# One exponential per channel block in two state-space stages: the decay arguments, the drive terms and the gate products are moved between engines

### Which function is being tuned?

```python
xr = x @ W_in.T
x_ssm, res = (xr[..., :inner], xr[..., inner:])
...
x_conv = jax.nn.silu(jnp.transpose(xc, (0, 2, 1)) + conv_b)
delta = jax.nn.softplus(x_conv)
A = -jnp.exp(A_log)
A_d = jnp.exp(delta[..., None] * A)
Bx = x_conv * x_conv

def step(h, inp):
    a_t, bx_t, c_t = inp
    h = a_t * h + bx_t[..., None]
    y = c_t * jnp.sum(h, axis=-1)
    return (h, y)
...
y = y_ssm * jax.nn.silu(res) + D * x_conv
return y @ W_out.T
```

```python
dA = jnp.exp(delta[..., None] * A)
dBx = delta[..., None] * B[:, :, None, :] * xc[..., None]

def step(h, inp):
    dA_t, dBx_t, C_t, x_t = inp
    h = dA_t * h + dBx_t
    y = jnp.einsum('bdn,bn->bd', h, C_t) + D * x_t
    return (h, y)
...
return y * jax.nn.silu(z) @ W_out
```

### What was edited?

In both stages VectorE now writes the whole argument of a block's exponential, delta times exp(A_log), as one product over 2048 elements (`rate`), and ScalarE turns it into decays with one activation of scale -1. The negation of the rates and the zeroing of the first steps ahead of the scans are gone; VectorE zeroes them in each block behind the exponential. In l0a ScalarE now copies u over the 16 states into a drive tile, and the scan is one of 2048 elements for each block; in l2a GpSimd forms the drive terms. The products for the gate and the skip are moved from ahead of the scans to behind the sums, and `py` is first copied to `y`. The memset of the pad stands ahead of the norm.

```diff
--- before.py
+++ after.py
@@ -2533,7 +2533,6 @@
     link(dve.tensor_scalar(delta[:, :, :], src, 0.0, None, ALU.max))
     dve.wait_ge(S.sem("log1p"), 1)
     link(dve.tensor_tensor(delta[:, :, :], delta[:, :, :], mag[:, :, :], ALU.add))
-    dve.sem_inc(S.sem("delta"), 1)
 
 
 def softplus_scalar(act, S, mag):
@@ -2560,8 +2559,7 @@
         xc, sx, gate = S.sb("xc", [P, IC, P]), S.sb("sx", [P, IC, P]), S.sb("gate", [P, IC, P])
         mag, delta, u = S.sb("mag", [P, IC, P]), S.sb("delta", [P, IC, P]), S.sb("u", [P, IC, P])
         decay = [S.sb(f"decay{b}", [P, STATES, P]) for b in range(IC)]
-        drive = [S.sb(f"drive{b}", [P, STATES, P]) for b in range(2 if selective else 0)]
-        skip = S.sb("skip", [P, IC, P])
+        drive = [S.sb(f"drive{b}", [P, STATES, P]) for b in range(2)]
         state = [S.sb(f"state{b}", [P, STATES, P]) for b in range(2)]
         y = S.sb("y", [P, IC, P])
         if selective:
@@ -2594,12 +2592,9 @@
             @block.vector
             def _(dve):
                 link = Link(dve, S.sem("dve_link"))
+                link(dve.memset(pad[:, :, :], 0.0))
                 norm_vector(dve, link, S, "n", R.x[:, :], xn[:, :], nw)
                 turn_vector(dve, S, "n", xT, pt)
-                link(dve.memset(pad[:, :, :], 0.0))
-                for c in range(IC):
-                    dve.memset(decay[c][:, :, 0:1], 0.0)
-                dve.sem_inc(S.sem("starts"), 1)
                 dve.wait_ge(S.sem("loads"), loads.total)
                 dve.wait_ge(S.sem("in_proj"), 1)
                 link(dve.tensor_copy(pad[:, :, TAPS - 1:], pi[:, :].rearrange("p (c t) -> p c t", c=IC)))
@@ -2616,49 +2611,52 @@
                 else:
                     softplus_vector(dve, link, S, xc[:, :, :], mag, delta)
                     link(dve.tensor_tensor(u[:, :, :], xc[:, :, :], xc[:, :, :], ALU.mult))
-                flat = lambda ap: ap[:, :, :].rearrange("p n t -> p (n t)")
-                wide = lambda ap: ap.unsqueeze(1).broadcast_to([P, STATES, P])
+                dve.wait_ge(S.sem("minus_a"), 1)
+
+                def rate(c):
+                    dve.tensor_tensor(decay[c][:, :, :],
+                                      delta[:, c, :].unsqueeze(1).broadcast_to([P, STATES, P]),
+                                      alog[:, c, :].unsqueeze(2).broadcast_to([P, STATES, P]),
+                                      ALU.mult).then_inc(S.sem("rate"), 1)
+
+                dve.sem_inc(S.sem("u"), 1)
+                rate(0)
+                rate(1)
+                if selective:
+                    dve.wait_ge(S.sem("bc"), 16)
+                for c in range(IC):
+                    b = c % 2
+                    dve.wait_ge(S.sem("decay"), c + 1)
+
+
+                    link(dve.memset(decay[c][:, :, 0:1], 0.0))
+                    flat = lambda ap: ap[:, :, :].rearrange("p n t -> p (n t)")
+                    dve.wait_ge(S.sem("drive"), c + 1)
+                    if c >= 2:
+                        dve.wait_ge(S.sem("summed"), c - 1)
+                    link(dve.tensor_tensor_scan(flat(state[b]), flat(decay[c]), flat(drive[b]), 0.0, ALU.mult,
+                                                ALU.add))
+                    if selective:
+                        link(dve.tensor_tensor(state[b][:, :, :], state[b][:, :, :], bc[:, STATES:, :], ALU.mult))
+                    dve.sem_inc(S.sem("state"), 1)
+                    if c + 2 < IC:
+                        rate(c + 2)
+                dve.wait_ge(S.sem("summed"), IC)
+                link(dve.tensor_copy(y[:, :, :], py[:, :].rearrange("p (c t) -> p c t", c=IC)))
                 dve.wait_ge(S.sem("gate"), 1)
                 link(dve.tensor_tensor(gate[:, :, :], gate[:, :, :], pg[:, :].rearrange("p (c t) -> p c t", c=IC),
                                        ALU.mult))
-                for c in range(IC):
-                    dve.tensor_scalar(skip[:, c, :], xc[:, c, :], dskip[:, c:c + 1], None, ALU.mult)
                 if selective:
-                    dve.wait_ge(S.sem("bc"), 16)
-                else:
-                    link(dve.tensor_tensor(gate[:, :, :], gate[:, :, :], xc[:, :, :], ALU.mult))
-
-                def driven(c):
-                    link(dve.tensor_tensor(drive[c % 2][:, :, :], wide(u[:, c, :]), bc[:, 0:STATES, :], ALU.mult))
-
-                if selective:
-                    driven(0)
-                for c in range(IC):
-                    b = c % 2
-                    if selective and c + 1 < IC:
-                        driven(c + 1)
-                    if c >= 2:
-                        dve.wait_ge(S.sem("summed"), c - 1)
-                    if selective:
-                        dve.wait_ge(S.sem("decay"), STATES * (c + 1))
-                        link(dve.tensor_tensor_scan(flat(state[b]), flat(decay[c]), flat(drive[b]), 0.0, ALU.mult,
-                                                    ALU.add))
-                        link(dve.tensor_tensor(state[b][:, :, :], state[b][:, :, :], bc[:, STATES:, :], ALU.mult))
-                    else:
-                        for n in range(STATES):
-                            dve.wait_ge(S.sem("decay"), STATES * c + n + 1)
-                            last = dve.tensor_tensor_scan(state[b][:, n, :], decay[c][:, n, :], u[:, c, :], 0.0,
-                                                          ALU.mult, ALU.add)
-                        link(last)
-                    dve.sem_inc(S.sem("state"), 1)
-                dve.wait_ge(S.sem("summed"), IC)
-                sums = py[:, :].rearrange("p (c t) -> p c t", c=IC)
-                if selective:
-                    link(dve.tensor_tensor(y[:, :, :], sums, skip[:, :, :], ALU.add))
+                    for c in range(IC):
+                        link(dve.scalar_tensor_tensor(y[:, c, :], xc[:, c, :], dskip[:, c:c + 1], y[:, c, :],
+                                                      ALU.mult, ALU.add))
                     link(dve.tensor_tensor(y[:, :, :], y[:, :, :], gate[:, :, :], ALU.mult))
                 else:
-                    link(dve.tensor_tensor(y[:, :, :], sums, gate[:, :, :], ALU.mult))
-                    link(dve.tensor_tensor(y[:, :, :], y[:, :, :], skip[:, :, :], ALU.add))
+                    link(dve.tensor_tensor(y[:, :, :], y[:, :, :], xc[:, :, :], ALU.mult))
+                    link(dve.tensor_tensor(y[:, :, :], y[:, :, :], gate[:, :, :], ALU.mult))
+                    for c in range(IC):
+                        link(dve.scalar_tensor_tensor(y[:, c, :], xc[:, c, :], dskip[:, c:c + 1], y[:, c, :],
+                                                      ALU.mult, ALU.add))
                 dve.sem_inc(S.sem("y"), 1)
                 dve.wait_ge(S.sem("out_proj"), 1)
                 dve.tensor_tensor(R.x[:, :], R.x[:, :], po[:, 0:DIM], ALU.add)
@@ -2672,17 +2670,19 @@
                 act.wait_ge(S.sem("conv"), 1)
                 act.activation(sx[:, :, :], xc[:, :, :], ACT.Sigmoid).then_inc(S.sem("sigmoid"), 1)
                 act.wait_ge(S.sem("loads"), loads.total)
-                act.activation(alog[:, :, :], alog[:, :, :], ACT.Exp).then_inc(S.sem("a"), 1)
-                act.wait_ge(S.sem("a"), 1)
-                act.activation(alog[:, :, :], alog[:, :, :], ACT.Copy, scale=-1.0).then_inc(S.sem("a"), 1)
+                act.activation(alog[:, :, :], alog[:, :, :], ACT.Exp).then_inc(S.sem("minus_a"), 1)
                 softplus_scalar(act, S, mag)
-                act.wait_ge(S.sem("starts"), 1)
-                act.wait_ge(S.sem("a"), 2)
-                act.wait_ge(S.sem("delta"), 1)
+                if not selective:
+                    act.wait_ge(S.sem("u"), 1)
                 for c in range(IC):
-                    for n in range(STATES):
-                        act.activation(decay[c][:, n, 1:], delta[:, c, 1:], ACT.Exp, scale=alog[:, c, n:n + 1]).then_inc(
-                            S.sem("decay"), 1)
+                    if not selective:
+                        if c >= 2:
+                            act.wait_ge(S.sem("state"), c - 1)
+                        act.activation(drive[c % 2][:, :, :], u[:, c, :].unsqueeze(1).broadcast_to([P, STATES, P]),
+                                       ACT.Copy).then_inc(S.sem("drive"), 1)
+                    act.wait_ge(S.sem("rate"), c + 1)
+                    act.activation(decay[c][:, :, :], decay[c][:, :, :], ACT.Exp, scale=-1.0).then_inc(
+                        S.sem("decay"), 1)
 
             @block.tensor
             def _(pe):
@@ -2718,6 +2718,17 @@
                 for c in range(IC):
                     last = pe.matmul(po[:, 0:DIM], y[:, c, :], w_out[:, c, :], start=(c == 0), stop=(c == IC - 1))
                 last.then_inc(S.sem("out_proj"), 1)
+
+            if selective:
+                @block.gpsimd
+                def _(pool):
+                    pool.wait_ge(S.sem("u"), 1)
+                    pool.wait_ge(S.sem("bc"), 16)
+                    for c in range(IC):
```

(4 more changed lines are left out.)

### What does the profiler show before the change?

One profiled execution on the slowest core, in us unless ns is written; L12 is line 12 of the kernel. 1 busy time (PEld: TensorE's weight loads), 2 busy tenths in 40 slices (PEclk: granted clock), 3 DMA queues, 4 the chain that ended last, 5 costly groups with the idle time before them and its releaser, 6 DMA issues. The chain is left out here.

```text
span 2841.2 us, 59206 instructions
## 1 busy us (share of the span) xinstructions
PE 2372.3 (83%) x22114; PEld 1473.6 (52%) x22114; DVE 1839.3 (65%) x3061; ACT 1230.6 (43%) x1989; POOL 490.4 (17%) x282
## 2 busy tenths in 40 slices
PE   3399997999996576999994778999997458999978
PEld 3344433666664463666663734665555334555547
DVE  7566666888886516666643148777775667777721
ACT  2145554333332444777773213333331335555542
POOL 0045552000000000000000015555663000000000
PEclk6699998999998796999996889999998678999989
DMA  7467785566662265767650613222221136767626
GB/s 235 163 230 245 251 271 177 150 172 178 174 180 83 78 223 143 172 153 169 156 119 25 223 58 109 105 102 90 90 90 39 55 91 146 160 153 161 149 59 238
DMA packets 255634, 416.39 MB, mean 147 GB/s; under 512 B 32177, under 2 KB 216854, under 8 KB 255354
## 3 DMA queue, kind: packets, MB, share of 16 engines
q1 hardware_dynamic: 255482, 414.17, 50.7%
HBM read 323.26 MB, written 90.85 MB: 146 GB/s over the span
## 5 line engine op out<-in xcount | busy, mean ns | idle before, releaser
L2284 PE MATMUL l2x_kf<-l2x_w,l2x_nin 128*128 128x512 f32 x784 | 342.6, 597 | 6.7 <-DMA l2x_nin<-scratch_nT 6.6
L1479 DVE CUSTOM_DVE_ANT_0 l1x_junk<-l1x_pm,l1x_mrow,l1x_top 128x896 bf16<-128x896 f32 x224 | 247.1, 1148 | 117.0 <-PE l1x_pm L1633 105.7
L1479 DVE CUSTOM_DVE_ANT_0 l3x_junk<-l3x_pm,l3x_mrow,l3x_top 128x896 bf16<-128x896 f32 x224 | 246.0, 1148 | 88.8 <-PE l3x_pm L1633 88.3
L1561 ACT ACTIVATE l1x_prob<-l1x_ring,l1x_mask_col 128x512 f32<-128x512 f32 x392 | 247.8, 684 | 114.8 <-PE l1x_ring L1653 113.6
L1564 ACT ACTIVATE l3x_prob<-l3x_ring 128x512 f32<-128x512 f32 x392 | 213.0, 595 | 161.6 <-PE l3x_ring L1657 161.6
L2284 PEld LDWEIGHTS l2x_kf<-l2x_w,l2x_nin 128*128 128x128 f32 x784 | 148.9, 191 | 192.1 <-issue 189.6
L2266 ACT ACTIVATE l2x_fsq<-l2x_f 128x1024 f32<-128x1024 f32 x98 | 103.6, 1057 | 288.2 <-DVE l2x_f L2231 288.2
L1050 ACT ACTIVATE l0x_att_pt<-l0x_att_pt 128x1024 f32<-128x1024 f32 x99 | 104.7, 1058 | 261.7 <-DVE l0x_att_pt L989 261.7
L2330 POOL TENSOR_TENSOR l2x_gk<-l2x_f,l2x_ks 128x1024 f32<-128x1024 f32 x98 | 182.3, 1896 | 160.3 <-DVEq L2256 160.3
L1094 PE MATMUL l0x_att_pv<-l0x_wv,l0x_att_vin 128*128 128x512 f32 x392 | 194.4, 618 | 1.3 <-DVE l0x_att_tops L977 1.3
L2231 DVE TENSOR_TENSOR l2x_f<-l2x_kf,l2x_bias 128x1024 f32<-128x1024 f32 x98 | 120.0, 1225 | 88.2 <-PE l2x_kf L2284 76.3
(11 more groups left out here) (689 smaller groups left out, 4699.1 us busy)
## 6 DMA issues: line engine op xcount, KB each, us to landing
l1x_kt<-scratch_KS SPq DMA_DIRECT2D x84, 448.0 KB, 9.2
l3x_kt<-scratch_KS SPq DMA_DIRECT2D x84, 448.0 KB, 9.0
scratch_KT<-l0x_max_kf SPq DMA_DIRECT2D x28, 896.0 KB, 6.8
l0x_att_kt<-scratch_KT SPq DMA_DIRECT2D x56, 448.0 KB, 7.6
scratch_KS<-l0x_side_kp SPq DMA_DIRECT2D x14, 1344.0 KB, 13.7
scratch_KS<-l2x_side_kp SPq DMA_DIRECT2D x14, 1344.0 KB, 6.0
l0f_w<-L_ffn_exp_w SPq DMA_DIRECT2D x16, 1024.0 KB, 6.3
l1f_w<-L_ffn_W SPq DMA_DIRECT2D x16, 1024.0 KB, 6.2
```

Of the source, the lines that this page charges most:

```text
L1479: dve.tensor_tensor_reduce(junk[x % 2][:, :, :], pm[x % 2][:, :, 0:SPLIT], mrow[b][:, :].rearrange("p (s k) -> p s k", s=2), 1.0, top[1 - ...
L1561: ins = act.activation(into, scores, ACT.Exp, bias=R.mask_col[:, bass.ds(m * TILES + n // 4, 1)])
L2284: last = pe.matmul(pf[u][:, n, :], nin[b][:, c, t * P:(t + 1) * P], w[:, c, n * BANK:(n + 1) * BANK], start=(c == 0), stop=(c == DC - 1))
```

### What were the times without the change?

| | before |
|---|---|
| median of 3 runs | 2847.47 us (2843.44 to 2849.36) |
| the profiled execution's own time | 2843.44 us |
| its span in the profile | 2841.2 us |
| VectorE busy | 1839.3 us (65%) |
| TensorE matmul busy | 2372.3 us (83%) |
| ScalarE busy | 1230.6 us (43%) |
| GpSimd busy | 490.4 us (17%) |
| stage l0a | about 911.7 to 965.0 us of the span |
| stage l2a | about 2219.1 to 2294.2 us of the span |

### Faster or slower?

The edit cost 1.0% of the run time.

| | before | after |
|---|---|---|
| median | 2847.12 us (4 runs) | 2874.88 us (4 runs) |
| ratio, 95% interval | | 1.0101 (1.0087 to 1.0115) |
| span of the profiled execution | 2841.2 us | 2870.2 us |
| VectorE busy | 1839.3 us | 1862.6 us |
| ScalarE busy | 1230.6 us | 1215.3 us |

The kernel became 1% slower, 28 us where 10.5 had been forecast. The two stages account for it: +10.5 us in l0a and +20.3 in l2a, the rest of the span changed by -1.8 us, so that the spans differ by 29.0.

A forecast was written before the change was run, and what follows sets the result against it. VectorE was taken to set the end of the two scan stages. l0a's +8.4 us (+5.5 to the scans' end, +2.9 tail) and l2a's +2.3 made about +10.5 us: 2858 us, range 2851 to 2864.

The forecast's parts named there:

- GpSimd beside VectorE costs little: l2a, drives on GpSimd beside VectorE's rates: no slowdown, from additions of 1225 ns in l2x and 1223 in l0x.
- each drive is ready before its scan: l2a: GpSimd forms four drives of about 3.8 us, each finished before the scan that needs it.
- The price of GpSimd's product: l2a: about 3.8 us for each drive on GpSimd, by 1.9 us for half the size.
- l2a's scan stretch: l2a: first scan near 2254 as before, rounds near 9.2 us, scans ending within 0.5 us of before.
- l0a's scan stretch: l0a: first scan near 939.5, scans at 4.42 us and rates at 2.3, end near 962.5, +5.5 us.
- The longer tail: Behind the sums: more copies, products and chained operations, +2.9 us in l0a and +2.1 in l2a.
- a way to win time back: Stages behind l0a and l2a: lighter TensorE work might leave a higher clock; 0.3% of 2372 us gives back 7 us.
- The memset of the pad: Moved ahead of the norm, it vanishes under TensorE's wait of 2.06 us for w_in.
- the case for not slower: Whole kernel: a higher clock behind gives about 2851 us, within earlier scatter; chance of same 0.12, of faster 0.04.

### Why was the prediction wrong?

The prediction was 2858 us, within 2851 to 2864, from +8.4 us in l0a and +2.3 in l2a. The direction came out, the size did not: 2874.88 us, a ratio of 1.0101 (1.0087 to 1.0115). By the traces l0a grew by 10.5 us and l2a by 20.3. One step carries most of the miss; a cost left out behind the tails and too low a price for GpSimd's product come on top.

**The step that failed: GpSimd beside VectorE costs little.** The prediction let GpSimd form the drive terms of l2a beside VectorE's rates, priced each rate at 2.29 us and put nothing on the two running side by side. The main cause of the measured outcome is that in l2a VectorE's products with two inputs in SBUF can't run while GpSimd's product runs. GpSimd forms a drive tile in 4.5 us, and VectorE's rate, issued 0.01 us behind it, takes 6.64 us; in l0a, where GpSimd does nothing, the same line takes 2.29. Four rates at 4.35 us more are 17.4 us in which VectorE stands. A little of it falls into what had been slack: the stretch from u to the last product with C grew by 16.4 us, and with 2.3 us of longer tail and 1.8 of slower projection that makes l2a's 20.3. Three runs show the mechanism. With the drives on VectorE the rates fell to 2.29 us, and the stage to 86.7 us from 96.7, in spite of four more products of 2.29 us there. With GpSimd's drives started behind the rates, the rates took 2.29 us, but the scan that found GpSimd busy took 8.62 in place of 4.42, and the stage stayed at 96.3. Where, in the same run, a scan started 0.08 us ahead of GpSimd's product, it kept 4.42 us and GpSimd's product took 8.63 in place of 4.5. With delta in PSUM, so that the rate has only one input in SBUF, it took 2.29 us with GpSimd at work all the time, and the stage took 87.8 us.

The Trainium skill states this, in SBUF — State Buffer, section "Who interferes with whom": "A DVE instruction with two SBUF inputs contends with a GpSimd instruction that reads SBUF", and "Issue order, not op shape, decides who blocks." The traces agree in both: 2.29 against 6.64 us for the first, and for the second 8.62 us for the scan in one round, 8.63 for GpSimd's product in the next.

**Why the evidence misled.** The prediction compared two elementwise operations of 128x1024, an addition of 1225 ns in l2x, where GpSimd works, and one of 1223 ns in l0x (it is a subtraction), in a stretch where it doesn't, and took them for any VectorE operation. But they read `kf` and `ps` from PSUM: one SBUF input each. The row was right, and it was a row of another kind of operand. The l2a rates read `delta` and `alog`, both from SBUF. Rows of the right kind stood in the same trace, of the kernel before, earlier in l0x. There GpSimd adds 448 elements a partition, and VectorE takes the maximum of two tiles in SBUF:

```profile
427.06 1.13 POOL L760 TENSOR_TENSOR l0x_max_kf<-l0x_max_terms 128x448 f32<-128x448 f32 x1
427.12 2.02 DVE L613 TENSOR_TENSOR l0x_max_running<-l0x_max_running,l0x_max_near 128x1792 bf16<-128x1792 bf16 x1 [1.23 <-ACT l0x_max_near L666]
...
438.41 1.09 DVE L613 TENSOR_TENSOR l0x_max_running<-l0x_max_running,l0x_max_near 128x1792 bf16<-128x1792 bf16 x1 [1.07 <-ACT l0x_max_near L666]
438.50 1.99 POOL L760 TENSOR_TENSOR l0x_max_kf<-l0x_max_terms 128x448 f32<-128x448 f32 x1
```

Where GpSimd is first it keeps 1.13 us and the maximum takes 2.02; where the maximum is first it keeps 1.09 and GpSimd takes 1.99. The forecast that each drive is ready before its scan held, and it didn't help: each rate had waited for a drive by then.

**The price of GpSimd's product was low.** It was put at 3.8 us, as twice 1.9 for half the size, and measured 4.49 to 4.54 undisturbed. Since VectorE stands for as long as GpSimd works, this size enters the time, unlike in the prediction.

**l2a's scan stretch.** It was forecast to end within 0.5 us of before, with the first scan unmoved. From the end of u to the start of the first scan there were 6.2 us before and 13.4 after, and each of the two rounds with a rate took 13.6 us where 9.2 was forecast.

**l0a's scan stretch came out about as forecast.** From the end of u to the end of the last scan it was 23.5 us before and 28.45 after, +4.95 against a forecast of +5.5. A rate took 2.29 us, a scan of 2048 elements 4.42, a copy or an exponential of 2048 1.91, all close to what was forecast. Sixteen small scans had taken 5.16 us, so the long scan saves 0.7 us a block, and it can't pay for a rate of 2.29.

**The longer tail came out about as forecast, but a term was left out behind it.** Behind the sums VectorE works 4.4 us in l0a and 3.7 in l2a, against 1.4 before, about as forecast. Left out was that TensorE idles for it. Ahead of the output projection it idled 4.56 and 3.84 us, against 1.57 before, its granted clock fell from 1.00 to 0.54 and 0.50, and the projection took 3.55 and 3.78 us against 1.99: 3.3 us more in the two stages. With the tail put back alone the projections took 1.99 us at a clock of 1.00, and the stages were 2.6 and 2.7 us shorter; the time of the whole kernel was 27.7 us above the kernel before, against 27.8 for the changed one, so a gain of the whole isn't shown. The idle time isn't all of it: in four kernels with 3.84 us of it in l2a the projection took from 2.66 to 3.78 us. The prediction had thought of the clock only as a way to win time back. The stages between l0a and l2a took 1249.7 us after and 1253.0 before, but with the same code in them 1249.4 to 1254.3 us over all seven traces, so no such gain is shown either.

**The rest.** The memset of the pad, moved ahead of the norm, cost nothing in l2a, where the input projection starts 5.2 us into the stage in both. (The 2.06 us of waiting that the prediction set against it are l0a's; in l2a it was 2.29.) In l0a it starts 0.85 us later, on the load of w_in, and u ends 0.5 us later; that is a DMA's arrival, and no run took it apart. Another 0.5 us of l0a's 10.5 passes between its last scan and the tail, 4.47 us in place of 3.98: when the last scan ended TensorE was still summing the block before, at a mean granted clock of 0.81 for the two blocks. The stages outside of the two took 1.8 us less in sum, within that scatter. The 2851 us of the case for not slower were not within the scatter of the times before, as the prediction has it: these ended at 2849.36. The change in l0a alone made the kernel 8.9 us slower, ratio 1.0038 (1.0026 to 1.0050), close to the forecast of 8.4, and partly by luck: the stage itself grew by 10.5 us, 2.1 more than forecast. l2a grew by 18.0 more than forecast, so nearly all of the miss of 17 us is l2a's.

### What carries over to other kernels?

Before work is moved to GpSimd, list what VectorE runs meanwhile and where each of its inputs lies: with two inputs in SBUF the two engines take turns, and moving a product then costs its whole GpSimd time (4.5 us against 2.29 us on VectorE itself). As proof that two engines overlap, take only a row with the same number of SBUF inputs. And an operation put between two TensorE stretches can be paid for a second time in its stage, when TensorE's granted clock falls behind the longer gap (3.3 us in the two stages here), so it is worth a try to do such work ahead of the sums.

### What did the runs show of the hardware?

- The wait for the other engine is inside an operation's duration, with no idle time and no releaser. What gives it away is one line with two durations, 2.29 and 6.64 us.
- A `tensor_tensor_scan` over two SBUF tensors is shut out like a product: 4.42 us alone, 8.62 us when it started 0.1 us into a GpSimd product.
- The hold-up works both ways, by order of start: a GpSimd product issued 0.08 us behind a scan took 8.63 us in place of 4.5.
- A rate with one input in PSUM and one in SBUF takes 2.29 us beside GpSimd, no more than with both in SBUF and GpSimd idle.
